# Skip term of a Mamba-2 block moved into the TensorE accumulation, inputs loaded in the order of use, output norm in two VectorE operations

## Chip, cores and metric

One Trainium2 chip, all 8 cores, each an independent program over its own quarter of one of two sequences. The metric is the device time in microseconds of the slowest core, median over runs.

## What is computed

One layer over x of shape (2, 4096, 256), float32, in three parts that are added:

```python
xn  = layernorm(x)
z, xBC, dt = split(xn @ W_in)                 # 512, 768, 8 columns
dt  = softplus(dt + dt_bias)
x_, B, C = split(silu(causal_conv(xBC)))      # 4 taps; 512, 128, 128 columns
y   = ssd(x_ * dt, -exp(A_log) * dt, B, C)    # 8 heads of 64, state of 128
y   = y + x_ * D                              # the skip term, D per head
y   = rmsnorm(y * silu(z)) * rms_w
h   = xn + y @ W_out
out = x + layernorm(h) * ln_g + ln_b + tanh(xn @ F1 @ F2 @ F3 + f_bias)
```

## The kernel before

A core owns 1024 tokens, 8 blocks of 128 (b = 0..7), and first runs over the 3072 tokens ahead of them (24 blocks, zeros where the sequence has not begun) only to get the state with which its own part begins. Blocks are handled in groups of three (k = 0..10). Groups 0 to 7 are the front stage, which goes backwards through the tokens: layer norm, projection, convolution, and a weighted sum of B times x that stays in one accumulator in PSUM (`st_bank`). Groups 8 to 10 are the core's own tokens, with the convolution as before and then, per block b: the decay matrix (`exponents`, `decay`, `weigh`), `y_off` (the state's part) and `y_diag` (the block's part), the sum and gate (`scale_off`, `sum_y`, `apply_gate`), `square` and `rms_scale`, the transposes (`transpose_y`, `y_high`, `y_low`), `out_project`, and the last norm. The 1040-column weights are kept as a rounded high part and a low rest, and one product takes three matmuls.

Each engine runs a list of calls written out by hand in the source; the semaphores only keep data dependencies, so the order of an engine's work is exactly the order of its list. All large loads and stores are issued from one queue (SyncE), the small ones from ScalarE.

The steps that the change and the prediction touch:

- `skip_x(b)` (GpSimd, L580): `xd = xr * D`, 512 columns. `add_skip(b)` (GpSimd, L585): `t1 = t1 + xd`. `sum_y(b)` (VectorE, L1163) waits for it and adds `yd_bank`.
- `y_diag(b)` (TensorE, L2188): eight matmuls of 64 columns, one per head, each of its own accumulation, into `yd_bank`; each is recorded as two instructions. `yd_bank` is also used by `transpose_y` (L2207) and read by `y_high` and `y_low`.
- the last norm: `last_h` (VectorE L1180), `last_stats`, `last_sums`, `last_variance` (GpSimd L608), `last_scale` (L612 and L613), `last_shift` (L617), `last_apply` (ScalarE L1723), `last_gain` (GpSimd L621), `output` (GpSimd L628). For the last block gain and output are on VectorE (L1187, L1194).
- the loads: x in groups of three blocks (`load(k)`), the convolution's and dt's weights in one transfer, z's in another, then three of the branch (`f1t`, `f2t`, `f3`), `w_out`, and eleven small ones.
- `f_inner` (TensorE L2117) forms F2 times F3 and stands in TensorE's list ahead of `transpose_x(1, 0)`. `exp_a` (ScalarE L1565) stands between `conv_high(0)` and `conv_high(1)` and waits for three loads of `A_log`.

Of the kernel before, what the change touches and what calls it, by code (L numbers as in the profile page):

```python
# [41 lines left out]
ZC, CC, FC = 0, DI, DI + CONV  # L42
WC = FC + D
# [11 lines left out]
def log1p_coefficients():  # L55

    w = (1 - np.cos(np.pi * (np.arange(64) + 0.5) / 64)) / 18
    s = np.sqrt(w)
    fit = np.polynomial.Chebyshev.fit(w, 2 * np.arctanh(s) / s, LOG_TERMS - 1, domain=[0, 1 / 9])
    return [float(c) for c in fit.convert(kind=np.polynomial.Polynomial).coef]  # L60

# [39 lines left out]
def program(nc, x, valid, w_in, conv_w, conv_b, dt_bias, a_log, d_skip, rms_w, w_out, ln_g, ln_b,  # L101
            f1t, f2t, f3, f_bias, out):
# [4 lines left out]
    with ExitStack() as ctx:  # L107
# [6 lines left out]
        def sems(name, n):  # L114
# [5 lines left out]
            for n in ("conv0", "conv1", "zf_bank", "yd_bank", "tok0", "tok1", "small", "st_bank")]  # L120
# [13 lines left out]
        rmsw = sb("rmsw", [P, KI])  # L134
        cw = sb("cw", [P, CT, TAPS])
        cb = sb("cb", [P, CT])
        vld = sb("vld", [P, BB])
        dtb = sb("dtb", [P, H])
        a_neg = sb("a_neg", [P, SH])
        d_bc = sb("d_bc", [P, H])  # L140
# [65 lines left out]
        xd = sb("xd", [P, 2, DI])  # L206
# [16 lines left out]
        shift2 = sb("shift2", [P, OB])  # L223
# [4 lines left out]
        (l_conv, l_z, l_taps, l_alog, l_bias, l_valid, l_f, l_wo, l_rms, l_skip, l_fb, l_ln) = map(sem, (  # L228
            "l_conv", "l_z", "l_taps", "l_alog", "l_bias", "l_valid", "l_f", "l_wo", "l_rms", "l_skip", "l_fb", "l_ln"))
# [14 lines left out]
        (bg_in_psum, bg_read, xr_in_psum, xr_done, xdt_done, xwo_done, xd_done, e_in_psum, e_done, m_done, yoff_in_psum,  # L244
         t1_done, ty_done, yc_in_psum, ya_done, yg_done, ss_done, rr_done, yt_in_psum, yts_done, ytl_done, o_in_psum, h_done) = map(sem, (
             "bg_in_psum", "bg_read", "xr_in_psum", "xr_done", "xdt_done", "xwo_done", "xd_done", "e_in_psum", "e_done",
             "m_done", "yoff_in_psum", "t1_done", "ty_done", "yc_in_psum", "ya_done", "yg_done", "ss_done", "rr_done", "yt_in_psum",
             "yts_done", "ytl_done", "o_in_psum", "h_done"))
        (f_in_psum, ft_done, res_done, bias_done, final_hg, final_out, z_in_psum, gate_done, st2_done, mv2_done, ve2_done, rs2_done, shift2_done, hn_done, hg_done,
         out_done) = map(sem, (  # L250
             "f_in_psum", "ft_done", "res_done", "bias_done", "final_hg", "final_out", "z_in_psum", "gate_done", "st2_done", "mv2_done", "ve2_done", "rs2_done",
             "shift2_done", "hn_done", "hg_done", "out_done"))
# [29 lines left out]
        def _(sp):  # L282
            def load(k):

                if k >= RING:
                    sp.wait_ge(xn_done, k - RING + 1)
                n = blocks_of(k)
                sp.dma_start(xin[:, k % RING, 0:n], x_t[:, first_block(k):first_block(k) + n, :]).then_inc(x_loaded[k % RING], 16)

            def store(b):  # L290
                sp.wait_ge(*((out_done, b + 1) if b < OB - 1 else (final_out, 1)))
                sp.dma_start(out_t[:, b, :], obuf[:, b % 2]).then_inc(stored[b % 2], 16)

            w_rows = w_in.rearrange("(k p) n -> p k n", p=P)
# [5 lines left out]
            sp.dma_start(f1s, f1t.rearrange("(k p) n -> p k n", p=P)).then_inc(l_f, 16)  # L300
            sp.dma_start(f2s, f2t.rearrange("(k p) n -> p k n", p=P)).then_inc(l_f, 16)
            sp.dma_start(f3s, f3.rearrange("(k p) n -> p k n", p=P)).then_inc(l_f, 16)
            sp.dma_start(wo[:, :, :], w_out.rearrange("(k p) n -> p k n", p=P)).then_inc(l_wo, 16)
            sp.dma_start(rmsw[:, :], rms_w).then_inc(l_rms, 16)
            for row in (0, LO):
                sp.dma_start(fb[row:row + 1, :], f_bias.unsqueeze(0)).then_inc(l_fb, 16)
            sp.dma_start(d_bc[:, :], d_skip.partition_broadcast(P)).then_inc(l_skip, 16)
            sp.dma_start(lng[:, :], ln_g.partition_broadcast(P)).then_inc(l_ln, 16)
            sp.dma_start(lnb[:, :], ln_b.partition_broadcast(P)).then_inc(l_ln, 16)
            for k in range(RING, GROUPS):  # L310
# [7 lines left out]
        def _(pool):  # L318
# [88 lines left out]
            def dt_biased(k):  # L407
                n = blocks_of(k)
                v = vv[:, 0:n * H].rearrange("p (j h) -> p j h", h=H)
                if k == 0:  # L410
                    pool.wait_ge(l_bias, 16)
# [56 lines left out]
            def valid_dt(k):  # L468

                pool.wait_ge(soft, SOFT * k + 14)  # L470
                if k < KF:
                    if k == 0:
                        pool.wait_ge(l_valid, 16)
# [54 lines left out]
            def z_low():  # L528
                pool.wait_ge(h_z, 1)
                g.tensor_tensor(wl[:, :, ZC:ZC + DI], win[:, :, 0:DI], wh[:, :, ZC:ZC + DI].bitcast(F32), ALU.subtract).then_inc(r_z, 1)  # L530

            def c_low():
                at = CC + TC * P
                pool.wait_ge(h_z, 2)
                g.tensor_tensor(wl[:, :, at:at + P], win[:, :, DI + TC * P:DI + (TC + 1) * P], wh[:, :, at:at + P].bitcast(F32),
                                ALU.subtract).then_inc(r_z, 1)

            def out_weights():

                pool.wait_ge(l_wo, 16)  # L540
                pool.wait_ge(l_rms, 16)
# [34 lines left out]
            def skip_x(b):  # L576
                pool.wait_ge(xr_done, b + 1)
                if b == 0:
                    pool.wait_ge(l_skip, 16)
                g.tensor_tensor(heads(xd[:, b % 2]), heads(xr[:, b % 2]), per_head(d_bc[:, :]), ALU.mult).then_inc(xd_done, 1)  # L580

            def add_skip(b):
                pool.wait_ge(t1_done, b + 1)
                pool.wait_ge(xd_done, b + 1)
                g.tensor_tensor(t1[:, b % 2], t1[:, b % 2], xd[:, b % 2], ALU.add).then_inc(ty_done, 1)  # L585
# [1932 lines left out]
```

## Time and profile before

| | us |
|---|---|
| median of 3 runs (248.34 to 252.43) | 248.63 |
| the profiled execution | 247.63 |
| its slowest core, first to last instruction | 245.9 |
| the other cores | 241.8 to 245.8 |
| busy on that core: TensorE / VectorE / ScalarE / GpSimd | 214.1 / 189.9 / 183.4 / 182.2 |

The profile is that of core 7, the slowest. Its granted TensorE clock is 1.00 (2.4 GHz) nearly throughout. Busy time is from the start to the modelled end of each instruction; TensorE's instructions overlap one another, so what one costs in a full queue is the distance from its start to the next one's, not its duration. Some 1.7 us of the profiled execution lie outside the span. The front stage lasts to about 150 us, the own blocks to 234 us, and then the last block drains.

### The profile page before, as it was taken

What the parts mean: (1) busy time and instruction counts of PE and PEld (TensorE: products, weight loads), DVE (VectorE), ACT (ScalarE), POOL (GpSimd) and SP (SyncE); (2) the same over time, 40 slices, a digit from 0 to 9 for tenths busy, and PEclk for the clock granted to TensorE, in tenths of its full rate; (3) what the DMA queues carried; (4) which work ended last, traced back from release to release, by engine and by line L of the source; (5) the groups of instructions that cost most, each with busy time, mean ns of one, the idle gap of its engine ahead of it and who ended that gap; (6) DMA issues with size and microseconds to landing.
All of it is one profiled execution on the core that took longest, in us unless ns stands there. A gap on an engine that the chain in (4) does not pass through costs nothing. (4 is left out here: it accounts for less than half of the span.)

```text
span 245.9 us, 4462 instructions; the slowest of 8 cores (241.8 to 245.9 us)
## 1 busy us (share of the span) xinstructions
PE 214.1 (87%) x1252; PEld 177.8 (72%) x1252; DVE 189.9 (77%) x399; ACT 183.4 (75%) x347; POOL 182.2 (74%) x437
## 2 busy tenths in 40 slices
PE   0246796899999999999989999989999999999980
PEld 0144695787887887887879877868897878786870
DVE  2052579999999999889986986988857986867753
ACT  0525469999999998989889987666897589865440
POOL 2107335675898785796976796796589999999994
PEclk9999999999999999999999999999999999999999
DMA  5678202210201000000000000000000000100101
GB/s 123 175 230 270 65 1 69 64 64 0 67 0 44 1 4 0 3 0 1 3 1 0 0 0 3 0 1 3 3 3 0 21 3 0 43 1 3 43 4 64
DMA packets 9564, 8.48 MB, mean 34 GB/s; under 512 B 2370, under 2 KB 9028, under 8 KB 9540
## 3 DMA queue, kind: packets, MB, share of 16 engines
q1 hardware_dynamic: 7892, 8.14, 10.6%
q10 hardware_dynamic: 1648, 0.04, 0.4%
q8 instruction: 11, 0.18, 0.3%
q14 instruction: 13, 0.11, 0.2%
HBM read 7.14 MB, written 1.05 MB: 33 GB/s over the span
## 5 line engine op out<-in xcount | busy, mean ns | idle before, releaser
L1047 DVE SCALAR_TENSOR_TENSOR u<-conv,cw,u 128x384 f32<-128x384 f32 (+1 forms) x174 | 102.3, 597 | 11.7 <-ACT u L1648 8.7
L2027 PE MATMUL conv<-xhl,wh 128*128 128x388 f32 (+1 forms) x232 | 66.6, 370 | 3.9 <-DVE u L1047 3.8
L2027 PEld LDWEIGHTS conv<-xhl,wh 128*128 128x128 f32 x232 | 40.7, 193 | 13.3 <-issue 12.6
L1648 ACT ACTIVATE u<-conv,cb,cw 128x384 f32<-128x384 f32 (+1 forms) x58 | 38.2, 659 | 6.5 <-PE conv L2027 6.1
L2027 PE MATMUL conv<-xhl,wl 128*128 128x388 f32 (+1 forms) x116 | 39.4, 340 | 0.0
L1661 ACT ACTIVATE xs<-u 128x768 f32<-128x768 f32 (+3 forms) x36 | 25.0, 703 | 1.8 <-issue 1.7
L517 POOL TENSOR_TENSOR xw<-xr,wts 128x512 f32<-128x512 f32 x24 | 24.9, 1047 | 0.3 <-issue 0.2
L2110 PE MATMUL st_bank<-xw,bt 128*128 128x512 f32 x48 | 23.9, 598 | 0.0
L2027 PEld LDWEIGHTS conv<-xhl,wl 128*128 128x128 f32 x116 | 22.4, 193 | 0.0
L2027 PE MATMUL zf_bank<-wh,xhl 128*128 128x512 f32 (+1 forms) x64 | 19.4, 355 | 0.0
L1595 ACT ACTIVATE xn<-xin,shift,rs 128x256 f32<-128x256 f32 x32 | 16.9, 595 | 2.2 <-POOL shift L371 2.2
L2037 PE MATMUL zf_bank<-ident,xn 128*128 128x128 f32 x37 | 7.4, 313 | 12.0 <-ACT xn L1595 10.4
L404 POOL TENSOR_TENSOR vv<-dtv 128x24 f32<-128x24 f32 (+1 forms) x11 | 2.8, 257 | 18.0 <-ACT dtv L1617 18.0
L2188 PEld LDWEIGHTS yd_bank<-xdt,mm 128*128 128x128 f32 x128 | 15.3, 192 | 1.1 <-issue 0.8
L1017 DVE TENSOR_TENSOR xhl<-zf_bank,xhl 128x384 fp32r<-128x384 f32 (+1 forms) x13 | 6.9, 529 | 11.7 <-ACT xhl L1610 11.7
L2188 PE MATMUL yd_bank<-xdt,mm 128*128 128x64 f32 x128 | 15.2, 272 | 0.4 <-DVE ytl L1172 0.4
L2037 PEld LDWEIGHTS zf_bank<-ident,xn 128*128 128x128 f32 x37 | 5.0, 160 | 13.8 <-ACT xn L1595 12.1
L1669 ACT ACTIVATE xr<-tok 128x512 f32<-128x512 f32 x24 | 14.1, 597 | 1.1 <-POOL xw L517 1.1
L1003 DVE BATCH_NORM_STATS2 st<-xin 128x6 f32<-128x256 f32 x32 | 11.4, 410 | 4.3 <-DMA xin<-in_x_dram 4.3
L1146 DVE TENSOR_TENSOR mm<-tok,btg 128x512 f32<-128x512 f32 x16 | 10.9, 681 | 4.4 <-ACT tok L1707 4.2
L1707 ACT ACTIVATE tok<-tok 128x512 f32<-128x512 f32 x16 | 9.4, 585 | 6.5 <-PE tok L2179 6.5
L2093 PE MATMUL tok<-ident,xs 128*128 128x128 f32 x96 | 13.8, 273 | 0.0
(194 smaller groups left out, 604.4 us busy)
## 6 DMA issues: line engine op xcount, KB each, us to landing
xin<-in_x_dram SPq DMA_DIRECT2D x10, 384.0 KB, 3.3
out_dram<-obuf SPq DMA_DIRECT2D x8, 128.0 KB, 1.7
lay<-in_w_in_dram SPq DMA_DIRECT2D x1, 776.0 KB, 10.0
lay<-in_w_in_dram SPq DMA_DIRECT2D x1, 512.0 KB, 15.4
mm<-in_w_out_dram SPq DMA_DIRECT2D x1, 512.0 KB, 12.7
lay<-in_f1t_dram SPq DMA_DIRECT2D x1, 256.0 KB, 13.9
lay<-in_f2t_dram SPq DMA_DIRECT2D x1, 256.0 KB, 12.4
lay<-in_f_dram SPq DMA_DIRECT2D x1, 256.0 KB, 13.0
```

Source lines behind the costliest of these rows:

```text
L517: g.tensor_tensor(heads(xw[:, at % RING]), heads(xr[:, n % 2]), per_head(wts[:, k % RING, j * H:(j + 1) * H]), ALU.mult)\
L1003: last = v.bn_stats(st1[:, j], xin[:, k % RING, j])
L1047: v.scalar_tensor_tensor(out=u[:, ct, 0:w], in0=conv_bank(k, ct)[:, at:at + w], scalar=cw[:, ct, t:t + 1], in1=u[:, ct, 0:w], op0=ALU.mult ...
L1595: last = s.activation(xn[:, k % RING, j], xin[:, k % RING, j], ACT.Identity, bias=shift1[:, j:j + 1], scale=rs1[:, j:j + 1])
L1648: s.activation(u[:, ct, 0:w], conv_bank(k, ct)[:, LEAD:LEAD + w], ACT.Identity, bias=cb[:, ct:ct + 1], scale=cw[:, ct, HALO:TAPS]).then_in ...
L1661: s.activation(xs[:, k % RING, cts, 0:w], u[:, cts, 0:w], ACT.Silu).then_inc(xs_done[part], 1)
L1669: s.activation(xr[:, n % 2], (tok0, tok1)[(S * k + j) % 2][:, :], ACT.Copy).then_inc(xc_done, 1)
L2027: last = mul(to, a, c, start=i == 0, stop=i == len(pairs) - 1)
L2037: last = tr(bank[:, tok(k, j)], xn[:, k % RING, j, kd * P:(kd + 1) * P], ident[:, :])
L2093: last = tr(bank[:, ct * P:(ct + 1) * P], xs[:, k % RING, ct, tok(k, j)], ident[:, :])
L2110: mul(st_bank[:, :], bt[:, k % 2, tok(k, j)], xw[:, at % RING], start=at == 0, stop=at == BB - 1).then_inc(st_in_psum, 1)
L2188: last = mul(yd_bank[:, cols], mm[:, b % 2, h], xdt[:, b % 2, cols], start=True, stop=True)
```

## The change

1. `skip_x` and `add_skip` are gone from GpSimd. Instead `y_diag(b)` first accumulates four matmuls of 128 columns, the convolution's output (`xs`, still with channels on partitions) against four 128x128 diagonal matrices of D in float32, and the eight head products add to that. The matrices are made once, on GpSimd, in `skip_diagonals`. `sum_y` now waits for `t1_done` alone.
2. `W_in` comes rearranged from the host as B, dt, x, z, C and is loaded in five parts, each with a semaphore of its own; group 0 of x comes in three transfers; groups 3 and 4 are issued ahead of z's weights and of `w_out`. The small inputs are packed by the host into one array of 94 columns, one transfer.
3. The last norm is `(hh - mean) * ln_g` and `that * rs2 + ft`, two VectorE operations for every block; `last_shift`, `last_apply` and GpSimd's `last_gain` and `output` are gone.
4. The lists of all five engines are written in a new order.

```diff
 load(0)
+load_weights(WB, P + H, l_part[0])
+load_weights(WX, 2 * P, l_part[1])
+load_weights(WX + 2 * P, 2 * P, l_part[2])
 load(1)
-sp.dma_start(win[:, :, DI:], w_rows[:, :, DI:]).then_inc(l_conv, 16)
 load(2)
-sp.dma_start(win[:, :, 0:DI], w_rows[:, :, 0:DI]).then_inc(l_z, 16)
 # f1s, f2s, f3s as before
+load(3)
+load_weights(WZ, DI, l_z)
+load_weights(WT, P, l_c)
+load(4)
 # w_out, f_bias, ln_g, ln_b
...
 def y_diag(b):
     pe.wait_ge(m_done, 2 * b + 2)
     pe.wait_ge(xdt_done, b + 1)
     take(yd_bank, ya_done, b + 1)
+    k, j = block_of(b)
+    if b == 0:
+        pe.wait_ge(diag_made, 1)
+    for ct in range(KI):
+        mul(yd_bank[:, ct * P:(ct + 1) * P], xs[:, k % RING, ct, tok(k, j)], d_diag[:, ct], start=ct == 0, stop=False)
     for h in range(H):
         cols = slice(h * HD, (h + 1) * HD)
-        last = mul(yd_bank[:, cols], mm[:, b % 2, h], xdt[:, b % 2, cols], start=True, stop=True)
+        last = mul(yd_bank[:, cols], mm[:, b % 2, h], xdt[:, b % 2, cols], start=False, stop=h == H - 1)
     last.then_inc(yc_in_psum, 1)
...
+def last_gain(b):        # VectorE
+    dve.wait_ge(mv2_done, b + 1)
+    v.scalar_tensor_tensor(out=hh[:, b % 2], in0=hh[:, b % 2], scalar=mv2[:, b, 0:1], in1=lng[:, :],
+                           op0=ALU.subtract, op1=ALU.mult).then_inc(hg_done, 1)
+def output(b):           # VectorE
+    dve.wait_ge(hg_done, b + 1)
+    dve.wait_ge(rs2_done, b + 1)
+    dve.wait_ge(res_done, b + 1)
+    v.scalar_tensor_tensor(out=obuf[:, b % 2], in0=hh[:, b % 2], scalar=rs2[:, b:b + 1], in1=ft[:, b],
+                           op0=ALU.mult, op1=ALU.add).then_inc(out_done, 1)
...
 # ScalarE, first calls
-small_loads() norm_apply(0) high_part(0, 0) high_part(0, 1) conv_high(0) exp_a() conv_high(1) conv_high(2) dt_out(0)
+small_loads() conv_high(0) conv_high(1) conv_high(2) norm_apply(0) exp_a() high_part(0, 0) high_part(0, 1) norm_apply(1)
...
 # VectorE, first calls
-norm_stats(0) norm_sums(0) low_part(0, 0) dt_split() low_part(0, 1) norm_stats(1)
+dt_split() norm_stats(0) norm_sums(0) norm_stats(1) norm_sums(1) conv_low(0) conv_low(1) low_part(0, 0)
...
 # TensorE, last calls
-y_off(7) branch_project(6) y_diag(7) out_project(6) transpose_y(7) branch_project(7) out_project(7)
+y_off(7) y_diag(7) out_project(6) branch_project(5) transpose_y(7) branch_project(6) out_project(7) branch_project(7)
```

The last three pairs stand for lists of one call per line. TensorE's first calls (transposes of group 0, `dt_project(0)`, `f_inner`, transposes of groups 1 and 2, `conv_project(0, 4)`) are the same in both.

## Rows read from the trace of the kernel before

**Rows 1.** Busy time by stretch: start:end length, then each engine's busy us (instructions), clock, DMA.
```profile
60.00:100.00 40.00, 39.15 (x230) 32.26 (x228) 38.50 (x90) 38.15 (x73) 32.18 (x97) 1.00 0.06 18
...
150.00:200.00 50.00, 49.19 (x316) 41.17 (x315) 41.82 (x79) 36.92 (x69) 40.71 (x73) 1.00 0.01 4
200.00:234.00 34.00, 33.33 (x216) 26.51 (x216) 25.78 (x47) 22.89 (x46) 33.59 (x47) 1.00 0.05 17
```

**Rows 2.** The chain that ended last: start, duration, engine, tile, line.
```profile
217.66 1.23 POOL t L585
...
223.53 1.97 PE yd_bank L2188 x16
...
232.22 1.75 PE yd_bank L2188 x16
...
234.76 1.10 DVE yg L1168
...
237.97 1.70 PE tok L2027 x12
...
241.20 0.55 POOL rs L612
...
243.30 0.42 DVE obuf L1194
```

**Rows 3.** Timeline of TensorE, 170 to 200 us: start, duration, instruction, count.
```profile
172.35 0.68 PE L2027 MATMUL tok<-woh,yts 128*128 128x256 f32 x1
172.87 0.28 PE L2027 MATMUL tok<-wol,yts 128*128 128x256 f32 x1
172.99 0.28 PE L2027 MATMUL tok<-woh,ytl 128*128 128x256 f32 x1
...
184.45 0.39 PE L2172 MATMUL small<-xs 128*128 128x128 f32 x2
184.67 1.02 PE L2201 MATMUL st_bank<-xw,btg 128*128 128x512 f32 x2
```

**Rows 4.** Timeline of the start, 0 to 45 us.
```profile
16.94 0.22 ACT L1565 ACTIVATE a_neg<-a_neg 128x24 f32<-128x24 f32 x1 [4.18 <-DMA a_neg<-in_a_log_dram]
...
20.48 2.08 PE L2117 MATMUL zf_bank<-lay 128*128 128x256 f32 x4 [4.54 <-DMA lay<-in_f_dram]
...
28.75 0.99 PE L2027 MATMUL conv<-xhl,wh 128*128 128x388 f32 x2
...
31.78 1.27 DVE L1047 SCALAR_TENSOR_TENSOR u<-conv,cw,u 128x384 f32<-128x384 f32 x2 [0.73 <-ACT u L1648]
```

**Rows 5.** DMA queues, 2 to 10 us: packets, MB, share of 16 engines.
```profile
q1 hardware_dynamic: 1092, 1.58, 68.5%
q10 hardware_dynamic: 1168, 0.02, 8.0%
```

**Rows 6.** Groups of instructions, 150 to 246 us: busy us, mean ns, idle before.
```profile
L585 POOL TENSOR_TENSOR t<-t,xd 128x512 f32<-128x512 f32 x8 | 10.2, 1270 | 1.3 <-DVE t L1154 1.2
...
L580 POOL TENSOR_TENSOR xd<-xr,d_bc 128x512 f32<-128x512 f32 x8 | 8.7, 1095 | 0.0
...
L628 POOL TENSOR_TENSOR obuf<-hh,ft 128x256 f32<-128x256 f32 x7 | 6.0, 865 | 0.0
...
L621 POOL TENSOR_TENSOR hh<-hh,lng 128x256 f32<-128x256 f32 x7 | 5.1, 731 | 0.0
...
L1180 DVE SCALAR_TENSOR_TENSOR hh<-tok,rr,xn 128x256 f32<-128x256 f32 x8 | 3.8, 476 | 2.6 <-PE tok L2027 2.4
```

**Rows 7.** Waits, 150 to 246 us: total us, times, longest.
```profile
DVE yg L1163 <- POOL t L585: 3.1, 4, 1.2
```

**Rows 8.** One source line, the gate on VectorE: duration ns min/median/max.
```profile
L1168 DVE TENSOR_TENSOR yg<-yg,lay x8: 679/708/1427, 161.9 to 234.8; 128x512 f32<-128x512 f32 x8
```

**Rows 9.** The same, 10 to 17 us.
```profile
q1 hardware_dynamic: 845, 1.08, 51.1%
```

**Rows 10.** The same, 17 to 21 us.
```profile
q1 hardware_dynamic: 1574, 1.35, 99.9%
```

More of the change, by code:

```diff
@@ L1 @@
+import itertools
 from contextlib import ExitStack
@@ L1257, in _ @@
             tap(1, 1, 1)
+            low_part(3, 0)
             tap(1, 1, 2)
-            norm_stats(6)
             tap(1, 2, 0)
@@ L1477, in _ @@
             last_stats(1)
-            tap(10, 0, 0)
-            weigh(3, 1)
+            last_gain(0)
+            output(0)
+            sum_y(3)
+            apply_gate(3)
+            tap(10, 1, 2)
             last_sums(1)
-            x_times_dt(3)
-            scale_off(3)
+            new_state(3)
+            tap(10, 0, 2)
             last_h(2)
             last_stats(2)
-            tap(10, 0, 1)
+            last_gain(1)
             last_sums(2)
-            weigh(4, 0)
-            sum_y(3)
@@ L1504, in _ @@
+            tap(10, 3, 2)
+            tap(10, 2, 0)
+            scale_off(4)
+            output(1)
             tap(10, 2, 1)
             tap(10, 2, 2)
+            weigh(5, 0)
+            last_h(3)
             new_state(4)
+            sum_y(4)
+            apply_gate(4)
+            low_rows(10)
+            y_low(4)
             weigh(5, 1)
-            last_h(3)
+            x_times_dt(5)
+            scale_off(5)
+            last_gain(2)
+            output(2)
+            weigh(6, 0)
@@ L1535, in _ @@
             last_sums(5)
-            y_low(6)
-            weigh(7, 1)
             scale_off(7)
+            last_gain(4)
+            output(4)
+            last_gain(5)
             sum_y(7)
@@ L1542, in _ @@
             last_stats(6)
+            y_low(7)
+            output(5)
             last_sums(6)
-            y_low(7)
+            last_gain(6)
             last_h(7)
@@ L1547, in _ @@
             last_sums(7)
-            final_gain()
-            final_output()
+            last_gain(7)
+            output(6)
+            output(7)
         @block.scalar
@@ L2401, in _ @@
-            exponents(2, 1)
-            z_project(5)
+            branch_project(0)
+            out_project(1)
+            conv_project(10, 5)
             dt_project(10)
-            out_project(1)
-            y_off(2)
-            conv_project(10, 5)
             exponents(3, 0)
-            y_diag(2)
             b_and_g(4)
             own_states(2)
-            branch_project(0)
+            y_diag(2)
+            exponents(3, 1)
+            b_and_g(5)
+            conv_project(10, 1)
@@ L2427, in _ @@
+            conv_project(10, 3)
+            y_off(4)
             transpose_y(3)
+            own_x_tokens(4)
             branch_project(2)
-            y_off(4)
             conv_project(10, 2)
+            out_project(3)
             exponents(5, 0)
+            y_diag(4)
+            own_states(4)
+            exponents(5, 1)
+            branch_project(3)
             sums(10)
-            out_project(3)
-            y_diag(4)
-            exponents(5, 1)
-            own_states(4)
-            branch_project(3)
+            own_x_tokens(5)
@@ L2438, in _ @@
+            transpose_y(4)
+            z_project(7)
+            y_off(5)
+            out_project(4)
+            exponents(6, 0)
             b_and_g(6)
-            transpose_y(4)
-            conv_project(10, 3)
-            y_off(5)
+            y_diag(5)
+            exponents(6, 1)
+            own_states(5)
             b_and_g(7)
-            own_x_tokens(5)
-            exponents(6, 0)
-            z_project(7)
-            out_project(4)
-            exponents(6, 1)
-            y_diag(5)
```

1057 lines of the change are left out of this document (491 added, 566 removed).

## Prediction

> **What bounds the kernel now.** I read the busy times by stretch first. In the front stage three engines are full together: between 60 and 100 us TensorE, VectorE and ScalarE are each busy over 38 of 40 us [rows 1]. So whatever starts this stage earlier is kept to its end; nothing in it has room to lose it again. In the own blocks, 150 to 234 us, TensorE is shown busy for 82.5 of 84 us, VectorE for 67.6, ScalarE for 59.8, and GpSimd for 74.3, of which 33.59 in the last 34 us [rows 1]. The chain of work that ended last agrees: up to 223 us it runs on GpSimd (the sum that `add_skip` makes, at 217.66, is one of its steps), and from there on TensorE and through the last block [rows 2].
>
> A full TensorE in this view can hide a wait, so I read starts in the timeline. In `out_project` the next matmul of 256 columns usually starts 0.12 us after the last one, as from 172.87 to 172.99, but after 172.35 it took 0.52, with no idle time shown [rows 3]. Going over all 532 matmuls of 150 to 234 us [rows 1] this way, distance to the next start less the usual distance of that form, I find 8 us above the usual distances. About 4 are in ten distances, 0.13 to 0.9 long; the rest are bits of 0.1 where the form changes, which look like cost and not like waiting. Two engines are therefore near their limit at once there: TensorE at 95%, GpSimd at 99% from 200 us on. That decides the question, since the change empties one and fills the other.
>
> **The start.** `exp_a` holds ScalarE for 4.18 us, until 16.94, for the loads of `A_log`; `f_inner` holds TensorE for 4.54, until 20.48, for the third branch weight; behind it stand the transposes of groups 1 and 2, and the first convolution matmul starts at 28.75, the first tap of VectorE at 31.78 [rows 4]. Two things change. The small loads made 1168 packets for 0.02 MB between 2 and 10 us beside the 1092 of the main queue [rows 5]; now they are one transfer of 128 rows. And ahead of the third branch weight stand 2.63 MB and not 3.29 (three groups of x 1.18, branch weights 0.79, and of `W_in` 0.66 instead of 1.32). At the same pace that is 18.5 us x 2.63 / 3.29 = 14.8 after 2.0, so 16.8.
>
> Walking the new lists with the durations of this trace: `conv_high` three times ends near 8.6, the norm of group 0 near 10.4 (its `norm_stats` now stands behind `dt_split`, which waits for a weight). `low_part(0, 1)` comes at 14.9, 1.7 later than before, since VectorE now takes the statistics of groups 1 and 2 and two `conv_low` first. `dt_project(0)` runs to 17.4, and `f_inner` starts then, not at 20.48: 3.1 us earlier. From there to the first convolution the chain is the same, 28.75 - 20.48 = 8.3 us, less about 1: before, the two norms of groups 1 and 2 stood on ScalarE in front of reading `f_inner`'s result, and now they are done by 17.6. That gives 24.7. TensorE is then also busy without the long pauses of before; here the first four matmuls of `f_inner` took 2.08 us [rows 4] at a granted clock shown as 1.00, later ones of the same form half of that, so up to 1.5 us more may come. I take 4.5 us, with 3 and 6 as ends. `dt_out(0)` moves behind `f_inner`, so the sums of group 0 come at about 31; they stand in TensorE's list ahead of `conv_project(0, 2)`, which VectorE needs only at about 34. SyncE's waits for the norms of groups 0 and 1 (`load(3)`, `load(4)`) now stand ahead of z's and c's weights and `w_out`. Those are wanted from about 40 us on: nothing.
>
> **GpSimd.** Out: eight `skip_x` 8.7, eight `add_skip` 10.2, seven `output` 6.0, seven `last_gain` 5.1 [rows 6], and sixteen operations of one column, about 0.19 each, 3.0: together 33 us of the 74 plus the drain. In: one product of 512 columns for the diagonals, about 1.1 as `skip_x`, in the front stage. GpSimd stops being a limit, and the 3.1 us that `sum_y` waited for `add_skip` [rows 7] go.
>
> **TensorE.** A float32 matmul of 128 columns is recorded as two instructions and takes 0.22 us of the queue (184.45 to 184.67) [rows 3]; the sixteen of a `y_diag` take 1.75, so 0.109 each [rows 2]. Four diagonals are 8 x 0.11 = 0.88 us a block, 7.0 in all. Nothing is taken off TensorE. Two `branch_project` (seven matmuls, 1.1 each) now stand behind `y_diag(7)` instead of ahead of it: -2.2. So up to the end of `y_diag(7)` there are 4.8 us more. Part of the 8 us above the usual distances will go with GpSimd's load; no row tells how much. The bounds are none and 5.5. I take 2.5, somewhat over half of the true waits, since the waits of 150 to 200 us come where GpSimd is busy only 40.7 of 50 [rows 1]. Own blocks: +2.3, ends -0.7 and +4.8.
>
> **VectorE and ScalarE.** Fourteen more operations of 256 columns on VectorE at 0.476 (as `last_h`, the nearest form) [rows 6], 6.7 us. They lie beside TensorE as long as VectorE has its 16 us of room in 150 to 234; if that cover were gone they would cost up to 6.7. ScalarE loses eight `last_apply`, about 0.6 each, and had room anyway.
>
> VectorE and GpSimd also get into each other's way: the gate takes 679 to 708 ns mostly and 1427 at worst [rows 8]. The Trainium skill, SBUF — State Buffer, section "SBUF: two separate sides", says that an operation of VectorE with two SBUF inputs and one of GpSimd that reads SBUF exclude each other for the whole instruction. That speaks against fourteen more such operations on VectorE; the maximum above agrees with the rule. GpSimd's list loses 30 long ones at the same time, so by the rule VectorE would gain rather than lose 1 to 2 us, which TensorE's limit would hide.
>
> **The end.** Before, from the end of `y_diag(7)` (233.97), sum and gate take to 235.86, TensorE standing ready [rows 2]. Now `out_project(6)` 1.4 and `branch_project(5)` 1.1 stand ahead of `transpose_y(7)`: +0.6. From the end of `out_project(7)` at 239.67 to 243.72 it took 4.05 [rows 2]. Now two shift operations, the activation and its handovers go, but `branch_project(7)` comes after `out_project(7)`, 1.1, then its tanh about 0.4, `add_input(7)` 0.73 (as `last_gain`, the same size) [rows 6], `last_scale(7)` 0.55 [rows 2] behind it in GpSimd's list, and `output(7)` 0.48, with handovers 3.5: -0.55. The end comes out even.
>
> **Sum.** -4.5 + 2.3 + 0.0 = -2.2: 245.4 against the profiled execution's 247.63. The median lies 1.0 above that execution, so 246.4.
>
> **Rivals.**
> (a) TensorE's waits go almost entirely and the start gives its full 6: -6 - 0.7 = -6.7, or 241.9. For it: GpSimd's 99% and the chain on it. Against it: before 200 us GpSimd was not full, and TensorE's pauses are as long there. A better order of the front stage would come out here too; from 100 to 150 us no engine was full. Chance 0.27.
> (b) The start gives little and the diagonals cost in full: slower than before. The mechanism is the early transfers. They now come in rows of 544 and 1024 bytes where the convolution's came in 3104. If the main queue keeps the pace of 10 to 17 us, 1.08 MB in 7 [rows 9], 154 GB/s, the branch weights land at 2 + 17.1 = 19.1 and the start gives 1.4. With +4.8 that is +3.4, or 252.0; with nothing at the start, 253.4 or more. It decides against the change once the start gives less than the own blocks cost. Against it: from 17 to 21 us, when the small loads were over, rows of mostly 1024 bytes ran at 1.35 MB in 4 us [rows 10], 337 GB/s. Chance 0.13. The Trainium skill, DMA: Bandwidth & Descriptors, section "Bandwidth", has the rule to batch transfers to 1 MiB or more; it speaks for this rival. The rate of 17 to 21 us, with transfers of 128 to 384 KB queued behind one another, does not agree with it.
> (c) The forecast, both terms near the values taken: 0.60.
>
> **How the numbers follow.** A measurement of this kernel can tell about 2% from no change: 243.66 and 253.60. Case (c) spans 3 to 6 at the start and -0.7 to +4.8 in the own blocks, so 242 to 250.5. Range 241.5 to 252.0: the low end of (a) and the part of (b) with some gain at the start lie inside. Faster by over 2%: most of (a) and the low edge of (c), 0.28. Slower by over 2%: the worse part of (b), 0.08. Within 2%: 0.64.
>
> **What would show it.** In the profile after: the third branch weight lands before 17.5 us and ScalarE has no wait for a load near 13; `f_inner` at 17 to 18; the first tap at 26 to 28.5; the sixteen matmuls and eight new instructions of a `y_diag` 2.6 us long; TensorE the only full engine from 150 us on, GpSimd at 50 to 60% there, VectorE with no wait for `t`; the chain of the last 40 us on TensorE. I am wrong if the first tap is later than 29, if the front stage gives back the lead by 150 us, if the own blocks take less than 83 or more than 89 us, or if a diagonal costs much more than 0.22 us.

## The result and the profile after

The changed kernel takes 249.45 us (median of 12 runs, 248.88 to 250.35), the kernel before beside it 248.90 (12 runs, 247.56 to 252.43). The ratio is 1.0052, 95% interval 1.0026 to 1.0077: a small loss, where a small gain (246.4) was forecast. Ratios, mean spans and ranges here and below leave disturbed executions out, medians do not.

The profiled execution has 247.7 us on its slowest core (before 245.9). Its page and its busy times by stretch (start:end length, then busy us of each engine) show that the load was moved as meant:

```profile
span 247.7 us, 4542 instructions; the slowest of 8 cores (245.8 to 247.7 us)
...
PE 221.2 (89%) x1316; PEld 184.3 (74%) x1316; DVE 196.1 (79%) x413; ACT 179.9 (73%) x339; POOL 151.9 (61%) x392
```

```profile
60.00:100.00 40.00, 39.38 (x229) 33.36 (x230) 36.04 (x81) 37.70 (x72) 30.44 (x99) 0.96 0.06 17
150.00:200.00 50.00, 49.65 (x323) 41.64 (x324) 39.91 (x78) 35.99 (x66) 23.46 (x47) 1.00 0.01 4
200.00:234.00 34.00, 33.55 (x227) 27.27 (x226) 27.70 (x53) 18.95 (x38) 23.08 (x33) 1.00 0.04 12
```

Against [rows 1], GpSimd (POOL) falls from 40.71 to 23.46 of 50 us and from 33.59 to 23.08 of 34. TensorE gets a little fuller still. Its granted clock from 60 to 100 us is 0.96, before 1.00.

The start, as a timeline (start, duration, engine, instruction, idle time before):

```profile
18.65 2.05 PE L2067 MATMUL zf_bank<-lay 128*128 128x256 f32 x4
...
25.39 0.60 PE L1977 MATMUL conv<-xhl,wh 128*128 128x388 f32 x2
```

`f_inner` starts at 18.65 instead of 20.48 and the first convolution at 25.39 instead of 28.75 [rows 4]; VectorE's first tap comes at 27.45 instead of 31.78. The first two matmuls of the convolution take 0.60 us instead of 0.99. The small loads are 144 packets and no longer 1168 between 2 and 10 us [rows 5]:

```profile
q1 hardware_dynamic: 1694, 1.51, 83.2%
q10 hardware_dynamic: 144, 0.05, 2.6%
```

The chain that ended last, from `y_diag(6)` on (start, duration, engine, tile, line):

```profile
225.75 0.89 PE yd_bank L2140 x8
226.64 1.73 PE yd_bank L2143 x16
...
232.85 0.89 PE yd_bank L2140 x8
233.74 1.73 PE yd_bank L2143 x16
235.47 1.48 PE tok L1977 x12
236.96 1.22 PE zf_bank L1977 x7
...
240.03 0.39 ACT ft L1643
...
240.49 0.82 POOL ft L607
...
244.44 0.52 POOL rs L615
245.04 0.48 DVE obuf L1147
```

Four diagonals take 0.89 us (L2140), the sixteen other matmuls 1.73. On this chain nothing of `add_skip` is left. From `y_diag(7)`'s end to the last output it is 10.05 us (235.47 to 245.52), before 9.75 (233.97 to 243.72, [rows 2]).

Put side by side on the two slowest cores, the lead goes like this: first tap -4.3; first tap of group 8 -4.2 (132.74, now 128.53); first tap of group 9 -2.3 (150.47, now 148.15); end of `y_diag(7)` +1.5; last output +1.8. So the start gave what was forecast for it, and everything behind group 8 costs 6.0 us more where 2.3 were forecast.

### The profile page after: what moved, and what is told of

Read it like the earlier page. It is cut to its first block, busy times and chain, and to the rows that moved or that the text cites. A ratio compares the mean times of both kernels' runs of the same rounds, so it can differ in the third digit from the quotient of the medians.

```text
span 247.7 us, 4542 instructions; the slowest of 8 cores (245.8 to 247.7 us)
## 1 busy us (share of the span) xinstructions
PE 221.2 (89%) x1316; PEld 184.3 (74%) x1316; DVE 196.1 (79%) x413; ACT 179.9 (73%) x339; POOL 151.9 (61%) x392
## 4 chain that ended last, share of the span: by engine, by line
PE 51%; DVE 16%; POOL 11%; issue 8%; ACT 7%; DMA 4%; SPq 1%; POOLq 1%; ACTq 0%; DVEq 0%
PE conv L1977 12%; DVE u L998 7%; PE zf_bank L1977 6%; PE yd_bank L2143 4%; PE st_bank L2060 4%; DMA xin<-in_x_dram 4%; PE tok L1977 4%; PE st_bank L2150 3%; ACT u L1612 2%; PE st_bank L2156 2%; PE yd_bank L2140 2%; POOL qq L455 2%; PE tok L2043 1%; PE yd_bank L2162 1%; DVE inner L1057 1%
## 5 line engine op out<-in xcount | busy, mean ns | idle before, releaser
L998 DVE SCALAR_TENSOR_TENSOR u<-conv,smalls,u 128x384 f32<-128x384 f32 (+1 forms) x174 | 102.6, 598 | 14.2 <-ACT u L1612 10.7
L1977 PE MATMUL conv<-xhl,wh 128*128 128x388 f32 (+1 forms) x232 | 65.5, 365 | 3.8 <-DVE u L998 3.6
L1612 ACT ACTIVATE u<-conv,smalls 128x384 f32<-128x384 f32 (+1 forms) x58 | 38.3, 660 | 7.0 <-PE conv L1977 6.3
L2060 PE MATMUL st_bank<-xw,bt 128*128 128x512 f32 x48 | 25.1, 619 | 0.4 <-POOL xw L525 0.4
L1977 PE MATMUL zf_bank<-wh,xhl 128*128 128x512 f32 (+1 forms) x64 | 20.1, 365 | 0.0
L592 POOL TENSOR_TENSOR rr<-ss,nhalf 128x1 f32<-128x1 f32 x8 | 5.4, 675 | 20.7 <-ACT junk L1676 20.5
L1977 PEld LDWEIGHTS zf_bank<-wh,xhl 128*128 128x128 f32 x64 | 11.5, 188 | 2.7 <-issue 0.7
```

The lines of the kernel that those rows point to most:

```text
L998: v.scalar_tensor_tensor(out=u[:, ct, 0:w], in0=conv_bank(k, ct)[:, at:at + w], scalar=cw[:, ct, t:t + 1], in1=u[:, ct, 0:w], op0=ALU.mult ...
L1612: s.activation(u[:, ct, 0:w], conv_bank(k, ct)[:, LEAD:LEAD + w], ACT.Identity, bias=cb[:, ct:ct + 1], scale=cw[:, ct, HALO:TAPS]).then_in ...
L1977: last = mul(to, a, c, start=i == 0, stop=i == len(pairs) - 1)
L2060: mul(st_bank[:, :], bt[:, k % 2, tok(k, j)], xw[:, at % RING], start=at == 0, stop=at == BB - 1).then_inc(st_in_psum, 1)
```

## Experiments

One table first, since all runs are read from it. Numbers are means over the eight cores of the profiled execution. From group 8 on, a step is the same on all eight cores to 0.1 us, but for `a_new_front` (0.9 and 0.5 in two steps), the seam of `a_tables_g8` (1.6) and the last step of `b_norm` and `b_norm_late` (1.0). The first tap differs by up to 4.6 us from core to core, the way from there to group 8 by 0.9 to 2.2. (In the changed kernel that way is 98.9 us on the one core whose granted clock stayed at 1.00 from 30 to 130 us, and 101.1 on the slowest core, with a mean of 0.97.) "tap 0" is the first tap of VectorE, "g8" and "g9" the first taps of groups 8 and 9 (of group 9 it is `tap(9, 4, 0)` in before's lists and `tap(9, 5, 0)` in the new ones), "yd" the start of the heads of a `y_diag`, "lh7" `last_h(7)`. The six columns from tap 0 to lh7 are the steps in us, the first of them from the start. "mean" is the mean span of the eight cores over the run's executions less that of the kernel before on the same chip (244.5 to 244.8; for the changed kernel itself it is 246.36 less 244.5), "range" the highest core less the lowest. The ratio is that of the slowest core's time. Names with b_ start from the kernel before, names with a_ from the changed one.

```
kernel          tap 0   to g8  to g9 to yd0 to yd7  to lh7   mean  range  ratio [95%]
before          30.8   100.3   17.8    8.3   73.3    7.6            4-5   1
after           27.4   100.0   19.6   10.9   74.6    8.2    +1.8    2.5   1.0052 [1.0026, 1.0077]
b_loads         29.6   100.4   17.7    8.3   73.3    7.6    -1.6    1.7   0.987  [0.983, 0.991]
b_smalls        28.5   100.2   17.7    8.3   73.3    7.6    -2.3    2.5   0.984  [0.980, 0.989]
b_smalls_x      29.1   100.6   17.7    8.3   73.3    7.6    -2.0    2.8   0.989  [0.985, 0.993]
b_diag          30.6   100.4   17.8    9.2   77.0    7.4    +3.8    3.9   1.016  [1.011, 1.022]
b_no_skip       30.4   100.4   17.8    8.3   70.7    7.6    -2.6    4.9   0.990  [0.986, 0.993]
b_norm          30.9   100.1   17.8    8.3   75.5    8.9    +1.9    4.7   1.009  [1.004, 1.014]
b_norm_late     30.6   100.2   17.8    8.3   74.0    9.1    +1.2    5.5   1.008  [1.004, 1.012]
a_no_skip       27.5    99.2   19.6   10.0   72.3    9.0    -0.8    2.3   0.992  [0.989, 0.995]
a_old_order     29.1   100.5   17.7    9.2   77.9    8.0    +2.8    2.0   1.005  [1.003, 1.008]
a_old_front     29.4   100.5   19.3   10.4   74.5    8.2    +4.0    2.1   1.009  [1.006, 1.012]
a_new_front     27.4   100.0   23.0   11.5   78.1    8.0    +7.7    3.2   1.030  [1.026, 1.034]
a_tables_early  27.0   104.5   18.6   10.6   74.5    8.2    +5.3    2.0   1.016  [1.012, 1.021]
a_tables_g8     27.8    99.2   21.2   10.7   74.6    8.2    +2.9    3.2   1.011  [1.007, 1.014]
```

### The skip term alone

`b_diag`: the diagonals in before's lists, nothing else changed. `b_no_skip` and `a_no_skip` leave the skip term D*x out of the result, so that its whole price can be read.

```diff
 # b_diag (y_diag); a_no_skip takes exactly these lines out of the changed kernel
+                for ct in range(KI):
+                    mul(yd_bank[:, ct * P:(ct + 1) * P], xs[:, k % RING, ct, tok(k, j)], d_diag[:, ct], start=ct == 0, stop=False)
 # b_diag and b_no_skip: all skip_x(b) and add_skip(b) out of GpSimd's list, sum_y waits for t1_done
```

> The kernel before with the skip term as diagonal matmuls and nothing else changed (old lists, old loads, old output norm). By my steps: TensorE +7.0, waits recovered 2.5, so +4.5 against before, 253.4. If the diagonals are hidden as far as GpSimd's relief reaches: -1 to +1, 249.

> The kernel before without skip_x and add_skip (the skip term is left out of the output), all else as it was. It tells what GpSimd's 19 us of skip work cost in the old order. If GpSimd was a limit of the own blocks (my step): 2.5 to 4 us faster than before, about 245.5. If it was only shown full and TensorE set the pace: under 1 us.

> The changed kernel without the diagonal matmuls (the skip term D*x is left out of the output), all lists as they are. Theory T: 6 to 7 us faster than the changed kernel, about 243. Theory J: the diagonals are partly hidden, 3 to 4 us faster, about 245.7.

Without the skip term, before is 2.6 us faster (mean core; 1.0% on the slowest). That is what `skip_x` and `add_skip` cost there. With diagonals instead it is 3.8 slower, so the diagonals cost 6.4 on the mean core, close to the 7.0 of 64 instructions at 0.11. In the table, the step between the first and the last `y_diag` goes 73.3, 70.7, 77.0. In the changed kernel the diagonals cost less, 2.7 (246.36 against 243.62 us without them).

### The loads alone

`b_loads` has all new loads (small arrays in one block, `W_in` repacked and in parts, x group 0 by block) with before's skip, norm and lists. `b_smalls` has only the packed small arrays. `b_smalls_x` adds x group 0 by block.

```diff
 # b_smalls, small_loads() on ScalarE's queue
-                act.dma_start(cw[:, :, :], conv_w.rearrange("(k p) n -> p k n", p=P)).then_inc(l_taps, 16)
-                act.dma_start(cb[:, :], conv_b).then_inc(l_taps, 16)
-                act.dma_start(dtb[:, :], dt_bias.partition_broadcast(P)).then_inc(l_bias, 16)
...
+                act.dma_start(smalls[:, :], small_in).then_inc(l_small, 16)
```

> The kernel before with the new loads alone: small arrays in one block, weights repacked in parts, x group 0 by block; skip, norm and all call lists as before. Theory K (the lead of the start is real and kept unless the new order of the calls loses it, as the prediction took it): first tap about 4 us earlier and last output 3 to 4 us earlier, ratio 0.984 to 0.989. Rival A (the front stage or the stretch where it meets the own blocks absorbs the lead in any order, because something other than the start paces it there): first tap 4 us earlier, but the lead shrinks to 0 to 1.5 us by the first y_diag, ratio 0.994 to 1.0. Between them, 0.989 to 0.994, both hold in part.

> The kernel before with the small arrays alone packed into one block with one load on ScalarE's queue (weights, x and everything else as before). All loads together gave 3.0 us on the slowest core, of which 1.6 on the mean core, and cut the spread of the cores' spans from 1.3 to 0.6 us. Theory Q (the many small loads in rows of a few bytes are what makes the cores start unevenly, and the packed block alone ends that): ratio 0.988 to 0.993, spread of the cores under 0.8 us. Rival W (the weights in parts do it, because TensorE's first work waits for a part instead of the whole): ratio 0.997 to 1.002, spread of 1.2 us or more.

> The kernel before with the small arrays packed and x group 0 loaded by block in three transfers. Packed arrays alone gave 0.984 with a first tap at 28.5 us on the mean core (before 30.8). In that run VectorE waited 5.4 us for x. If the statistics of block 0 can start with the first third, the first tap comes 0.5 to 1.5 us earlier and the ratio is 0.978 to 0.983; if the wait only moves to the weights, or the two more transfers delay the third block, 0.983 to 0.989.

The lead of the start is kept to about 0.1 us through all later steps in before's order: 1.2 us at the first tap and 1.1 at `last_h(7)` for `b_loads`, 2.3 and 2.4 for `b_smalls`. Packing the small arrays alone does the whole of it. Repacked weights in parts and x by block add nothing that the ratios could tell in this order (0.987 and 0.989 against 0.984, with intervals that overlap).

The main queue moved 1.75 MB from 2 to 10 us in `b_smalls` instead of 1.58 [rows 5], with the weights issued as before:

```profile
q1 hardware_dynamic: 1253, 1.75, 84.0%
q10 hardware_dynamic: 137, 0.05, 6.9%
```

`f_inner`, which had waited 4.54 us until 20.48 [rows 4], starts at 17.93:

```profile
17.93 2.08 PE L2109 MATMUL zf_bank<-lay 128*128 128x256 f32 x4 [2.20 <-DMA lay<-in_f_dram]
...
26.43 0.99 PE L2019 MATMUL conv<-xhl,wh 128*128 128x388 f32 x2
```

But that earlier start is not where the first tap gets its 2.3 us. In `b_loads` `f_inner` starts earlier still, on the mean core at 16.1 (before 20.5, `b_smalls` 17.0), and the first tap comes 1.1 us later than in `b_smalls`. There TensorE has `f_inner`'s result ready and waits for ScalarE to read it:

```profile
16.43 2.05 PE L2125 MATMUL zf_bank<-lay 128*128 128x256 f32 x4
...
23.80 0.87 PE L2045 MATMUL zf_bank<-ident,xn 128*128 128x128 f32 x3 [3.61 <-ACT lay L1588]
```

In before's list ScalarE comes to that reading only behind `exp_a`, `dt_out(0)` and the norms of groups 1 and 2, and from `dt_out(0)` to the reading it is 6.7 us on every core of before, `b_loads` and `b_smalls`. What the packing removes is ScalarE's wait in `exp_a` (3.6 us on the mean core, 4.18 in [rows 4]; none in both runs): `dt_out(0)` comes at 18.0 in before, 16.0 in `b_loads` and 15.3 in `b_smalls`, and the first taps follow in that order.

The slowest core gains more than the mean, 3.8 us against 2.3, because the cores start closer together: first taps lie between 27.9 and 29.5 us, before between 28.8 and 31.9.

### The output norm alone

`b_norm`: the two VectorE operations of the changed kernel in before's lists, the gain right behind the block's sums, the output just ahead of `last_h(b + 2)`. `b_norm_late` moves the gains of blocks 3 to 6 to where their result is needed.

```diff
 # b_norm, VectorE's list, for every block b; last_shift, last_gain, output leave GpSimd's list, last_apply ScalarE's
             last_sums(b)
+            last_gain(b)
...
+            output(b)
             last_h(b + 2)
 # b_norm_late
             last_sums(5)
-            last_gain(5)
             y_low(6)
...
+            last_gain(5)
             output(5)
```

> The kernel before with the output norm as two VectorE operations alone, in before's order. GpSimd loses the shift and two full-width operations per block, VectorE gains some 6.7 us in all by the prediction's bound. Theory G (GpSimd's load is what delays the own blocks, as the 2.6 us gained without the skip shows): half of that relief, ratio 0.993 to 0.998. Rival V (VectorE's added work comes onto the path, since it serves TensorE's operands): ratio 1.004 to 1.012. No change (0.998 to 1.003) would mean that both are hidden or cancel.

> As the run with the output norm alone in before's order (ratio 1.009), but the first of the two VectorE operations of blocks 3 to 6 is moved back: from right behind the block's sums to just ahead of where its result is needed, behind the operations that TensorE waits for. If the 1.9 us were a matter of places, ratio 0.998 to 1.004. If they are the price of VectorE's added work as such in a stretch that has no slack where it matters, 1.006 to 1.011.

This is the term that the prediction had at nothing. The norm on VectorE costs 1.9 us on the mean core, 1.2 with the later places, and 0.8 to 0.9% on the slowest either way. TensorE's waits from 158 to 250 us say how (engine, tile, line, what released it: total us, times, longest). Before:

```profile
PE tok L2178 <- DVE mm L1146: 0.7, 1, 0.7
PE yd_bank L2207 <- DVE yg L1168: 0.5, 1, 0.5
PE yd_bank L2188 <- DVE ytl L1172: 0.4, 1, 0.4
...
PE tok L2027 <- DVE ytl L1172: 0.2, 1, 0.2
```

and in `b_norm`:

```profile
PE tok L1993 <- DVE ytl L1134: 1.4, 1, 1.4
PE tok L2144 <- DVE mm L1108: 1.1, 2, 0.7
PE yd_bank L2154 <- DVE mm L1108: 0.9, 1, 0.9
...
PE yd_bank L2154 <- DVE ytl L1134: 0.4, 1, 0.4
```

VectorE as a whole had room, but its list is served in order. The chain that ended last in `b_norm` shows one place:

```profile
236.94 0.70 DVE yg L1125
...
238.47 0.96 DVE obuf L1158
...
239.55 0.50 DVE hh L1142
...
241.19 0.69 DVE ytl L1134
...
241.91 2.65 PE tok L1993 x12
```

Between the sum of block 7 (L1125) and the operand of `out_project(7)` (`ytl`, L1134) now stands an output of an earlier block, 0.96 us, and a gain of 0.51 at 240.75 in VectorE's timeline; TensorE waits for `ytl`. The step from `y_diag(7)` to `last_h(7)` is 1.1 longer on seven cores and 2.1 on the one shown, where that output took 0.95 us (0.47 in the median). The tail behind `last_h(7)`, 6.2 us before and 4.9 now, gives 1.3 back. The later places in `b_norm_late` recover 1.5 of the 2.2 us between the first and the last `y_diag`, but not the ratio, so its second expectation (1.006 to 1.011) is the one that holds: the places are a part of the price, and these places do not undo it.

### The order of the calls

`a_old_order` has every operation and load of the changed kernel with before's lists on all engines. `a_old_front` uses before's lists up to the first tap of group 9 and the changed ones from there; `a_new_front` the other way round.

```diff
 # a_old_order, TensorE, around the first y_diag (+ is before's order)
-            z_project(3)
             exponents(1, 0)
             y_diag(0)
-            conv_project(9, 3)
+            z_project(3)
+            conv_project(9, 2)
 # a_old_front / a_new_front: first part of each list ends with low_rows(8) on VectorE, spread_rows(8) on GpSimd,
 # conv_in(9, 4) on ScalarE, transpose_x(10, 0) / conv_project(9, 4) on TensorE; the rest in the other kernel's order
```

> The kernel after in all its operations and loads, but with the call lists of before on every engine. If the three parts simply add in the old order with the lead kept (diagonals +4.1 measured, loads -4, norm -1 to +1), the ratio to before is 0.996 to 1.004, up to 2 us faster than the kernel after (1.005), and the new order is what loses the lead. If the lead is absorbed in any order (rival A), the ratio is 1.009 to 1.018, 1 to 3 us slower than after, and the new order recovers part of what the diagonals cost.

> The kernel after in all its operations and loads; each engine's call list is that of before up to the first tap of group 9 (about 150 us) and that of after from there on. With all of before's lists (the run before this) the own blocks took 85.8 us from the first y_diag to the last last_h, with after's 82.7, but after's front order gave back 3 to 4 us between the taps of group 8 and that y_diag. Theory P (the new order loses in the front and wins in the own blocks, and the two can be had apart): 1 to 2.5 us faster than the kernel after, ratio to before 0.995 to 1.001. Rival (the back part is short only because its work was let wait: what it gains is what the junction lost): 1.003 to 1.008, no better than after.

> The kernel after with its own call lists up to the first tap of group 9 and before's lists from there. With the old front the step from the taps of group 8 to those of group 9 took 17.7 us, with the new one 19.6; the front part before that is the same length in both (100.1 us on the mean core). Theory F (the 1.9 us belong to the new front): they are lost here too and the old back costs its 85.8 us, ratio 1.008 to 1.016. Rival B (they belong to the back's calls that were drawn forward): 17.7 us again, and the whole falls to 0.996 to 1.003.

In before's order the three parts alone would add up to -1.6 + 3.8 + 1.9 = +4.1 on the mean core. Together they cost 2.8, in the new order 1.8. The starts of TensorE's matmuls tell where the difference lies. Add up, from the first tap of group 8 to the end of `y_diag(7)`, how far each start lies behind the last one, less the median distance of that form over these kernels: on the mean core this is an estimate of TensorE's waits, good for comparing kernels. It gives 4.2 us in before, 1.7 in `b_diag`, 1.6 in `b_no_skip`, 6.5 in `b_norm`, 2.5 in `a_old_order` and 3.9 in the changed kernel. So the norm adds 2.3 us of waits alone but only 0.8 beside the diagonals, which is about the 1.3 that the parts cost less together. From g8 to `last_h(7)` the changed kernel takes 113.3 us, `a_old_order` 112.8, before 107.0: the new order is hardly what costs there, and it wins nothing there either. It shifts work: the step from the first to the last `y_diag` is 3.3 to 3.5 shorter with the new back, whichever front precedes, but behind the old front the way from g8 to the first `y_diag` is 2.8 longer for it (29.7, in `a_old_order` 26.9). The expectation that the two gains could be had apart is refuted: `a_old_front` is slower than both whole orders, and `a_new_front` far slower. What the new order does win is 1.7 us at the first tap (29.1 to 27.4).

### Two operations on VectorE at the seam

Between the first taps of groups 8 and 9 the changed kernel has `decay_signs` and `decay_owners` on VectorE (139.8 to 147.2 us). Before, the former ran at 91 us. `a_tables_early` puts both into group 4, `a_tables_g8` both right behind `softplus_reciprocal(8)`.

```diff
 # a_tables_early, VectorE's list
             decay_tables()
+            decay_signs()
+            decay_owners()
             tap(4, 2, 0)
...
-            decay_signs()
             tap(8, 3, 0)
...
-            decay_owners()
             branch_bias()
 # a_tables_g8: the same two calls behind softplus_reciprocal(8)
```

> The changed kernel with one edit: VectorE makes its decay tables (decay_signs, decay_owners) right after decay_tables in group 4, as early as the kernel before did, and not in group 8. Theory J (the lead of 4 us is lost at the junction of the front stage and the own blocks, because two tiny VectorE table operations there stand still for 2.5 us beside a long GpSimd operation, and 2 us of table work stand ahead of them): 2 to 3.5 us faster than the changed kernel, about 246.5. Theory T (TensorE is full, so the diagonals' 7 us alone took the lead): no more than 0.5 us faster, 249.

> The kernel after with VectorE's decay_signs and decay_owners moved some calls earlier, ahead of the place where VectorE idles and GpSimd starts its long operations (right behind softplus_reciprocal of group 8). Theory J (these 5.6 us, in the new order set between the taps of group 8 and the own blocks, are what takes the lead there): the step from the taps of group 8 to those of group 9 shrinks by 1 to 2 us and the whole by as much, ratio to before 0.998 to 1.002. Rival (the junction is paced by TensorE's and ScalarE's work, so VectorE's place does not matter): 1.004 to 1.007, as after.

Both make it worse as a whole. In group 4 the two calls give 1.0 us at the seam and take 4.5 in the front stage, where VectorE is full. Right behind `softplus_reciprocal(8)` they take 1.6 at the seam. But neither run takes the long stand beside GpSimd away (the last section shows it); it passes to the next small operations in VectorE's list. Those are the two of `branch_bias`, 0.28 us each in the changed kernel, 0.92 and 2.37 in `a_tables_g8`, and in `a_tables_early`:

```profile
146.62 1.17 DVE L1063 CAST fb<-fb 1x256 fp32r<-1x256 f32 x1
147.81 2.38 DVE L1064 CAST fb<-fb 1x256 fp32r<-1x256 f32 x1
```

Where the 1.9 us at the seam lie can be read from `low_rows(8)`, which stands right ahead of the first tap of group 9 in VectorE's list. Before, and then in the changed kernel:

```profile
149.91 0.35 DVE L1127 SCALAR_TENSOR_TENSOR rows<-small,is_low,rows 120x128 fp32r<-120x128 f32 x1 [1.95 <-ACT rows L1638]
```

```profile
147.88 0.35 DVE L1078 SCALAR_TENSOR_TENSOR rows<-small,is_low,rows 120x128 fp32r<-120x128 f32 x1
```

It comes 17.2 us after the first tap of group 8 in before, `a_old_order` and `a_old_front`, and VectorE idles 1.95 us ahead of it. In the changed kernel and in `a_new_front` it comes after 19.4 us and VectorE has no pause, so VectorE's own list delays it. In that stretch `decay_signs`, `decay_owners` and `branch_bias` take 6.1 us, before (without `decay_signs`) 2.2. In `a_tables_early` it comes after 18.1 us. The 19.3 of `a_old_front` in the table has another reason: its first tap of group 9 is another tap, and it waits for ScalarE:

```profile
150.21 1.92 DVE L998 SCALAR_TENSOR_TENSOR u<-conv,smalls,u 128x384 f32<-128x384 f32 x3 [1.81 <-ACT u L1612]
```

### Back to GpSimd in the new order

`a_skip_pool` is the changed kernel with the skip term on GpSimd, `a_old_norm` with the norm on GpSimd and ScalarE, in places that I chose.

```diff
 # a_skip_pool, GpSimd's list, block 4 of 8
+            skip_x(4)
             weigh_x(4)
...
             decay_state(4)
+            add_skip(4)
 # a_old_norm: last_shift(b) behind last_scale(b), last_gain(b) and output(b) some calls later, last_apply(b) on ScalarE
```

> The kernel after with the skip term on GpSimd again (16 full-width operations there, no diagonals). Leaving the skip out altogether gave 246.6 us against 249.4, and leaving it out of before gave 2.6 us. If GpSimd, which has 23 us idle of each 40 in the own blocks of after, hides the skip there, the ratio is 0.991 to 0.996 and the diagonals cost 3 us more than what they replace in this order; if the ordered chain from t through the addition to the gate is on the path again, it is 0.999 to 1.006 and the diagonals pay for themselves.

> The kernel after with the output norm as before: shift, gain and sum on GpSimd, the scaling on ScalarE, set into after's lists by hand. In before's order the two VectorE operations cost 1.9 us on the mean core. Theory V (VectorE's operations lie on the path in the new order too): ratio to before 0.995 to 1.001, 1 to 2.5 us faster than after. Rival (in the new order, which was laid out around them, they are hidden, and my places for the GpSimd calls are worse): 1.005 to 1.012.

They give 1.056 (1.049 to 1.063) and 1.068 (1.062 to 1.074), outside everything expected. GpSimd stood waiting in line. In `a_skip_pool`, from 158 us on:

```profile
POOL rr L598 <- ACT junk L1698: 11.5, 2, 9.4
...
DVE yg L1135 <- POOL t L594: 7.4, 3, 3.8
...
POOL t L594 <- DVE t L1126: 5.9, 2, 5.5
```

GpSimd waited 9.4 us at once in a `rms_scale` with an `add_skip` behind it that VectorE needed. These two runs measure my places, not the price of the operations, and leave open what diagonals or norm cost against a well ordered GpSimd in the new order.

## Why the prediction was wrong

- **The start, -4.5: the size held, its terms did not.** Measured -4.3 on the slowest cores and -3.4 on the mean core. `f_inner` no longer waits for the third branch weight, but starts at 18.65, 1.8 us earlier, where 3.1 was forecast. From there to the first convolution it is 6.7 us (forecast 7.3), and from that to the first tap 2.1 (before 3.0), of which the prediction had only "up to 1.5 us more may come". The three add up to the forecast size partly by luck. The walk also put the gain on the smaller weights ahead of the branch weights. In before's order an earlier `f_inner` by itself gives nothing: the reading of `f_inner`'s result stands behind the two norms on ScalarE, which the prediction priced at about 1. Packed small arrays alone bring 2.3 us at the first tap of the mean core with all weights as before, all loads in before's order 1.2, and all loads in the new order, where both norms are done before `f_inner`'s result is there, 3.4. The Trainium skill, DMA: Bandwidth & Descriptors, section "Bandwidth", has the rule to batch transfers; for the rows of a few bytes the traces agree with it (1648 packets of the second queue became 144, ScalarE's wait in `exp_a` went, and the start came 2.3 us earlier).
- **"Whatever starts this stage earlier is kept to its end": right up to group 8, right to the very end in before's order** (`b_loads`, `b_smalls`). The remark under rival (a) that no engine was full from 100 to 150 us misreads the trace: TensorE was busy for 49.12 of these 50 us. Rival (b) foresaw a time above the one before, but its mechanism, a start that gives little, did not happen.
- **The diagonals, +7.0: right in before's order,** 6.4.
- **GpSimd's relief, -2.5: the size holds in before's order, and does not in the changed kernel.** It was a choice between 0 and 5.5 for all that leaves GpSimd, and no row gave it. `b_no_skip` shows 2.6 for the skip term alone, so the agreement is in part luck. In the changed kernel TensorE's waits, as estimated above, are 3.9 us and hardly fewer than the 4.2 before: the relief is eaten by waits for VectorE and by the new lists.
- **VectorE's norm, 0: the step that failed.** It was covered by "16 us of room in 150 to 234", which is a sum over a stretch. Measured +1.9 alone, +1.2 with four gains placed later. The room does not lie where the operations stand, and TensorE waits for the next operand behind them: 1.4 us once for `ytl`, before 0.2.
- **Two `branch_project` behind `y_diag(7)`, -2.2: failed.** No such gain is left over: with the same operations the new lists take 113.3 from g8 to `last_h(7)`, before's 112.8. By the estimate above TensorE's own work up to the end of `y_diag(7)` is 1.2 us less than in `a_old_order`, and its waits are 1.4 more. From the start of group 9 to the end of `y_diag(7)` it was 87.3 us on the slowest core, before 83.5: +3.8 where +2.3 was forecast. Another 1.9 went at the seam between groups 8 and 9, which had no term.
- **The end, 0.0:** +0.3. `add_input(7)` and the scale follow `branch_project(7)` as walked.
- **GpSimd at 50 to 60%:** 47% and 68% in the two stretches, 55% over both, as forecast. VectorE has no wait for `t`, as forecast.
- **Contention:** the gate's longest is 697 ns now (median 693), before 1427 [rows 8]. Its three long ones before (1427, 1223 and 1092 ns) each began while a GpSimd operation of 0.7 to 1.2 us ran. The Trainium skill, SBUF — State Buffer, section "SBUF: two separate sides", has this as an exclusive lock, and these rows agree. The eight gates took 7.2 us together and now take 5.5. The third long one stood on the chain before (234.76 in [rows 2]); on the chain of the changed kernel `out_project(6)` and `branch_project(5)` stand in its place.

The sum as measured on the slowest cores is -4.2 (to g8) + 1.9 (seam) + 3.8 (own blocks) + 0.3 (end) = +1.8 between the two profiled executions. The medians differ by only 0.55. The prediction had added 1.0 to come from the profiled execution to the median; for the changed kernel the two are equal (249.44 and 249.45 us). On the mean core the whole is +1.8 too; the slowest core is spared part of it because the cores lie closer together (range 2.5 us, before 4 to 5). This last gain had no term either, and without it the change would have lost about 0.7%.

What stays open is what makes TensorE wait longer in the new lists than in before's with the same operations (3.9 against 2.5 us), and how much of the 1.9 us at the seam is the stand beside GpSimd and how much the length of VectorE's list there. No run took the one away without the other.

The fastest kernel of all is `b_smalls`, 245.37 us: before, with the small arrays packed and nothing else, 0.984 of before and thus faster than both kernels of this case.

## What to carry to other kernels

Room on an engine summed over a stretch does not hide an operation put into its in-order list: name the operation behind it, who waits for that, and look for the idle time right there. Price a bundle by its parts, each in the old order, because here one part (the packed small arrays) was worth 1.6% and the others, with the larger edits, gave it all back. And where the metric is the slowest of eight cores, ask of a start what it does to the spread as well as to the mean.

## What the runs showed of the hardware

Two tiny operations of VectorE (128x4 and 128x6 elements) became four and nine times longer beside long operations of GpSimd. In the changed kernel:

```profile
143.74 1.06 DVE L1056 TENSOR_SCALAR own<-owner,sign 128x4 f32<-128x4 f32 x1
144.71 2.44 DVE L1057 TENSOR_SCALAR inner<-member,sign 128x6 f32<-128x6 f32 x1
```

and on GpSimd at the same time:

```profile
141.64 3.13 POOL L525 TENSOR_TENSOR xw<-xr,wts 128x512 f32<-128x512 f32 x3
144.74 2.39 POOL L554 TENSOR_TENSOR wol<-mm,woh 128x1024 fp32r<-128x1024 f32 x1
```

The second starts and ends with GpSimd's `out_low` to 0.04 us. Before, at 134.6 us, beside GpSimd operations of 24 columns, they took:

```profile
134.57 0.24 DVE L1105 TENSOR_SCALAR own<-owner,sign 128x4 f32<-128x4 f32 x1
134.73 0.26 DVE L1106 TENSOR_SCALAR inner<-member,sign 128x6 f32<-128x6 f32 x1
```

The two of `branch_bias` in `a_tables_early`, shown above, are the second case: 1.17 and 2.38 us, and 0.28 each in the changed kernel. The long one again lies beside `out_low` (2.45 us). So in this case it is not only operations with two large inputs, like the gate, that became longer beside a GpSimd operation.
